# Three Fori loops of a convolution, attention and experts kernel written out

**Profile.** The page is one execution under the profiler, slowest core; times in us unless marked ns, Lnnn a source line. Parts: engine busy times, 40 slices in busy tenths (PEclk is TensorE's granted clock), DMA queues, the critical chain, the costliest instruction groups (busy, mean ns, idle before and its releaser), DMA issues. The chain is left out here.

```text
span 2126.7 us, 39735 instructions
## 1 busy us (share of the span) xinstructions
PE 1889.8 (89%) x12215; PEld 1303.6 (61%) x12215; DVE 1308.4 (62%) x4064; ACT 985.2 (46%) x1714; POOL 824.2 (39%) x1169
## 2 busy tenths in 40 slices
PE   6999999868998889888989860999999999999996
PEld 3676666642443434333434430898898888988985
DVE  3556666538777777787777827455555555454543
ACT  1454455514555555555555530544544454454430
POOL 2455555552333333333333322144434443444432
PEclk9999999978999999988989985999999999999997
DMA  2366555773543344444444312133423333333266
GB/s 66 102 219 214 197 197 197 247 247 83 137 122 110 110 121 127 112 127 110 110 118 139 103 50 96 33 61 67 90 43 82 67 71 60 65 69 66 41 157 209
DMA packets 181668, 246.92 MB, mean 116 GB/s; under 512 B 29197, under 2 KB 144406, under 8 KB 175383
## 3 DMA queue, kind: packets, MB, share of 16 engines
q1 hardware_dynamic: 155604, 210.74, 32.0%
q0 software_dynamic: 24576, 33.57, 9.5%
q10 hardware_dynamic: 1348, 0.93, 0.1%
HBM read 127.20 MB, written 117.44 MB: 115 GB/s over the span
## 5 line engine op out<-in xcount | busy, mean ns | idle before, releaser
L1088 DVE CUSTOM_DVE_ANT_0 sums_seen<-s_ps,future 128x512 bf16<-128x512 f32 (+3 forms) x1024 | 454.0, 487 | 140.8 <-PE s_ps L918 121.5
L1066 ACT ACTIVATE prob<-s_ps 128x512 f32<-128x512 f32 x640 | 363.9, 599 | 332.8 <-PE s_ps L934 327.9
L1230 POOL TENSOR_SCALAR_AFFINE_SELECT prob<-prob 128x256 f32<-128x256 f32 (+1 forms) x640 | 231.6, 363 | 500.1 <-ACT prob L1066 490.1
L1466 PE MATMUL out_ps<-w_part,h_part 128*128 128x256 f32 x3072 | 365.7, 280 | 10.7 <-DVE out_part L1611 10.7
L1450 PE MATMUL h_ps<-exT_part,w_part 128*128 128x512 f32 x1536 | 362.6, 396 | 9.0 <-DVE exT_part L1566 6.9
L1410 POOL DMA_INDIRECT acc<-out,rows x128 | 205.9, 1608 | 417.5 <-DVE out L1614 314.5
L1466 PEld LDWEIGHTS out_ps<-w_part,h_part 128*128 128x128 f32 x3072 | 358.2, 189 | 12.1 <-DVE out_part L1611 12.1
L918 PE MATMUL s_ps<-k_stack,q_stack 96*128 96x512 bf16 (+3 forms) x1024 | 266.7, 324 | 91.3 <-DVE mx L1088 78.3
L1450 PEld LDWEIGHTS h_ps<-exT_part,w_part 128*128 128x128 f32 x1536 | 288.8, 190 | 71.8 <-DVE exT_part L1566 7.5
L1511 ACT ACTIVATE h_raw<-h_ps,b 128x512 f32<-128x512 f32 x256 | 176.3, 689 | 312.2 <-PE h_ps L1450 189.5
L1590 DVE TENSOR_TENSOR h_part<-h_raw,h_part 128x512 fp32r<-128x512 f32 x256 | 177.3, 693 | 198.1 <-ACT h_part L1511 198.1
(11 more groups left out here) (182 smaller groups left out, 2311.4 us busy)
## 6 DMA issues: line engine op xcount, KB each, us to landing
qk_dram<-qk_parts SPq DMA_DIRECT2D x64, 384.0 KB, 3.3
q_stack<-qk_dram SPq DMA_DIRECT2D x32, 768.0 KB, 6.3
k_stack<-qk_dram SPq DMA_DIRECT2D x32, 768.0 KB, 8.5
qk_dram<-qk_parts SPq DMA_DIRECT2D x64, 256.0 KB, 3.4
v_dram<-v_out SPq DMA_DIRECT2D x16, 1024.0 KB, 5.6
v<-v_dram SPq DMA_DIRECT2D x16, 1024.0 KB, 5.7
w_raw<-in_W SPq DMA_DIRECT2D x16, 1024.0 KB, 5.9
x_in<-in_x SPq DMA_DIRECT2D x16, 512.0 KB, 6.2
```

Of the source, the lines that this page charges most:

```text
L1066: nc.scalar.activation(prob[:, j % SLOTS, f, :], s2_ps[:, (j * FILLS + f) % 2, :], ACT.Exp, scale=DK ** -0.5).then_inc(s.e_done, 1)
L1088: last = nc.vector.tensor_tensor_reduce(spare[2 * x + n][:, 0:size], s1_ps[:, x, col:col + size], keep.future[:, N - size:N], 1.0, MASKED, ...
L1230: nc.gpsimd.affine_select(out=block, in_=block, compare_op=ALU.is_ge, fill=0.0, base=0, pattern=[[0, len(cols)], [1, P]][2 - len(block.sha ...
L1466: mm = pe.matmul(out_ps[:, i % 2, 0:C], h1[g % 2][a][:, f, i * P:(i + 1) * P], w2[c][:, f, :], start=(f == 0 and j == 0), stop=(f == FB - ...
```

**Old kernel.**

- time, median of 3 runs: 2127.64 us (2123.15 to 2128.9)
- the profiled execution's own time: 2128.62 us
- its span in the profile: 2126.7 us
- granted TensorE clock, mean: 0.937
- TensorE busy / VectorE / ScalarE / GpSimd: 1889.8 / 1308.4 / 985.2 / 824.2 us
- instructions counted: 39735
- projection, start of one image's query and key split on VectorE to the next: 25.0 to 25.3 us inside the loop
- instruction fetch queues (q8, q14), packets and MB: 65 and 1.06; 75 and 0.61

**Computes.**

```python
def _L0_conv_ref(x, ...):                       # stage 1: non-local block
    theta = einsum('oc,bcn->bno', theta_w, xf) + theta_b      # 64 channels
    phi   = einsum('oc,bcn->bon', phi_w, xf) + phi_b[:, None]
    g     = einsum('oc,bcn->bno', g_w, xf) + g_b
    attn  = softmax(einsum('bno,bom->bnm', theta, phi), axis=-1)
    z = einsum('co,bno->bcn', w_w, einsum('bnm,bmo->bno', attn, g)) + w_b
    return batch_norm(z) + x
...
def _L1_attn_ref(x, w_qkv, b_qkv, w_out, b_out): # stage 2: 16 heads of 16
    qkv = x @ w_qkv + b_qkv
    scores = where(causal, q @ k.T * dk ** -0.5, -inf)
    return softmax(scores) @ v @ w_out + b_out
...
def _L1_ffn_ref(x, Wg, W1, b1, W2, b2):          # stage 3: 8 experts
    Sm = swapaxes(softmax(x @ Wg.T), 1, 2)
    G, I = top_k(Sm, 128)                        # 128 tokens per expert and image
    h1 = gelu(ex @ W1 + b1)
    return zeros.at[..., I].add(G[..., None] * (h1 @ W2 + b2))
...
x = _L0_conv_ref(x, ...)
t = _to_tokens(x)
t = t + _L1_attn_ref(_ln_t(t), ...)
t = t + _L1_ffn_ref(_ln_t(t), ...)
```

**Modification.** Each of the three loops is replaced by a Python loop that writes every image or expert out, on each engine that ran it. Every count that a wait compares with is thereby a constant. `wait_apart` adds its increment only where the count is no constant, which is nowhere any more, so its waits stand directly before the next instruction, which takes them over. The mathematics and the order of the work on each engine stay as they are.

```diff
--- before.py
+++ after.py
@@ -59,7 +59,8 @@
 def wait_apart(eng, sem, count, passed):
 
     eng.wait_ge(sem, count)
-    eng.sem_inc(passed, 1)
+    if not isinstance(count, int):
+        eng.sem_inc(passed, 1)
 
 
 def chain(eng, sem, per_pass, b, passed=None):
@@ -335,12 +336,8 @@
         def steps(step):
 
             def all_of(eng):
-                for b in range(XS):
-                    step(b, b, 1, True)
-                with eng.Fori(1, B // XS) as i:
-                    for slot in range(XS):
-                        step(XS * i + slot, slot, i + 1, True)
-                step(B - 1, (B - 1) % XS, B // XS + 1, False)
+                for b in range(B):
+                    step(b, b % XS, b // XS + 1, b < B - 1)
             return all_of
 
         @block.sync
@@ -368,11 +365,9 @@
             for b in range(XS + 1):
                 load(b, b % XS)
             store(0)
-            with sp.Fori(1, B // XS) as i:
-                for r in range(XS):
-                    b = XS * i + r - XS + 1
-                    load(b + XS, (r + 1) % XS)
-                    store(b)
+            for b in range(1, B - XS):
+                load(b + XS, (b + XS) % XS)
+                store(b)
 
             for i in range(4):
                 sp.wait_ge(parts_stored[i], STORED)
@@ -824,16 +819,9 @@
         def images(step, end):
 
             def all_of(eng):
-                for b in range(2):
+                for b in range(B):
                     for j in range(PAIRS):
-                        step(b, b, 1, j, True)
-                with eng.Fori(1, B // 2 - 1) as i:
-                    for slot in range(2):
-                        for j in range(PAIRS):
-                            step(2 * i + slot, slot, i + 1, j, True)
-                for b in range(B - 2, B):
-                    for j in range(PAIRS):
-                        step(b, b % 2, B // 2, j, b < B - 1)
+                        step(b, b % 2, b // 2 + 1, j, b < B - 1)
                 end()
             return all_of
 
@@ -1332,16 +1320,9 @@
         def experts(group):
 
             def all_of(eng):
-                for e in range(2):
+                for e in range(E):
                     for g in range(GROUPS):
-                        group(e, e, 1, g, 2)
-                with eng.Fori(1, E // 2 - 1) as i:
-                    for slot in range(2):
-                        for g in range(GROUPS):
-                            group(2 * i + slot, slot, i + 1, g, 2)
-                for e in range(E - 2, E):
-                    for g in range(GROUPS):
-                        group(e, e % 2, E // 2, g, min(2, GROUPS * (E - e) - 1 - g))
+                        group(e, e % 2, e // 2 + 1, g, min(2, GROUPS * (E - e) - 1 - g))
             return all_of
 
         def following(e, slot, turn, g, ahead=1):
@@ -1375,7 +1356,7 @@
                 sp.dma_start(out_v[b], t3T[b % 2][:, :, :]).then_inc(image_stored[b % 2], 16)
 
             load(0)
-            with sp.Fori(1, E) as e:
+            for e in range(1, E):
                 load(e)
             for b in range(B):
                 load_image(b)
```

**Estimate beforehand.** TensorE was taken to bound the expert stage, the TensorE-VectorE hand-over attention; 16.5 + 1 + 0.5 + 2 + 2 = 22 us, less some returning as waits, made 20.6 us less: 2107 us, range 2094 to 2120.

**Effect.** New time over old: 0.9753, so faster.

The changed kernel takes 2075.84 us in the median (2073.91 to 2076.89), against 2128.27 us for the kernel before in the same series. The ratio is 0.9753, 95% interval 0.9739 to 0.9767: 52 us less, where 20.6 us less was predicted.

A forecast was written before the change was run, and what follows sets the result against it.

The forecast's parts named there:

- The jump term: Attention loop: removing five jumps back at about 3.3 us each gives 16.5 us.
- The increment term: Dropped increments ahead of each maximum on VectorE: 10 ns on each of TensorE's 178 waits, 2 us.
- GpSimd has slack: Dropped increments on GpSimd: the engine has slack there; no gain of their own was put in the sum.
- Waits on registers: Attention's twelve images: register waits seem nearly free, 48.00 against 47.53 us; dropping them gives 1 to 3 us.
- Expert stage and projection: Jumps outside attention: one in the expert stage gives 1 us, three in projection 0.5 us at most.
- The case against: Straight code stalls on instruction fetch, ten 3.3 us stalls over twelve newly straight images: 2144 us; slower had chance 0.05.

**Why the prediction was wrong.**

The change was forecast to save 20.6 us, to 2107 us, with a range of 2094 to 2120. It saved 52 us and ended at 2075.84 us. The direction was right, and both sources of the gain were named; two terms of the sum were too small, the jumps by 10 us and the increments by about 20, each for a reason that can be named.

**The main cause.** Attention alone gave 49 us of the 52. With the attention loop as one single pass, and nothing else changed, the kernel took 2102.37 us against 2127.86: the five jumps back are 25.7 us (22 to 29). With the changed kernel's 640 increments between VectorE's wait and its maxima put back, it took 2095.9 us against 2075.84: the increments are 20 us by these times, and 23 us by the ratios of both kernels to the kernel before, since they ran on different chips. Together that is 46 to 49 us; the rest is split between the two other loops (1.8 us for experts and 0.65 us for projection in the traces) and what is too small to tell apart.

**The jump term, forecast at 5 x 3.3 = 16.5 us, is 26 us.** The prediction took two single images without a jump, 48.00 and 47.53 us, from one with a jump, 51.11 us. Both controls are among the long ones, and the second is not all written-out code, as it crosses the end of the loop at 1162 us. In the kernel with one single pass (the trace is of its fastest run, 2097.19 us), where no image has a jump, the same two images took 45.86 and 47.56 us, and its ten images from 656.51 to 1123.18 us lay between 45.72 and 47.60 us, the longer ones at a clock of 0.93 and the shorter at 0.95. The longer stretch settles the price. The same ten images, first with five jumps and then with none (start:end, length, busy time and count of TensorE, its weight loads, VectorE, ScalarE and GpSimd, granted clock, share and GB/s of the DMA engines):

```profile
659.12:1150.66 491.54, 436.82 (x3210) 198.05 (x3210) 375.38 (x1671) 266.32 (x481) 157.09 (x420) 0.92 0.42 119
```

```profile
656.51:1123.18 466.67, 426.82 (x3211) 195.10 (x3210) 374.26 (x1671) 266.14 (x480) 157.17 (x421) 0.94 0.45 126
```

That is 24.9 us, 5.0 us for a jump: 2.0 us of it is TensorE's matmuls at the lower clock (436.82 against 426.82 us busy), the other 3 us gaps. The 48.00 us image lies ahead of the first jump (670.7 us) and cannot carry any of its cost; why it took 2 us more than with one pass is open. How a jump leads to the lower clock can be seen around the first one. The windows of the kernel before are these:

```profile
666.00:671.40 5.40, 5.39 (x59) 2.78 (x58) 4.16 (x18) 4.02 (x7) 1.57 (x5) 1.00 0.02 2
671.40:674.00 2.60, 0.65 (x3) 0.10 (x1) 0.17 (x1) 1.41 (x4) 0.82 (x3) 1.00 0.92 315
674.00:676.00 2.00, 1.34 (x11) 0.43 (x11) 1.92 (x8) 0.60 (x1) 0.00 (x0) 0.97 1.09 307
676.00:679.40 3.40, 3.40 (x21) 1.21 (x18) 1.89 (x10) 1.19 (x2) 1.06 (x3) 0.52 1.02 270
679.40:682.00 2.60, 2.60 (x21) 1.25 (x21) 1.97 (x8) 1.30 (x3) 0.78 (x3) 1.00 0.43 114
```

VectorE stands still in the second window, TensorE runs dry for want of a free bank (0.65 of 2.60 us busy), and from 676 us on its clock is at 1.2 GHz for over 3 us. The page "TensorE: Matmul & The Clock Gate" of the Trainium skill (Part 1: The HAM clock gate) says that the clock is granted by how busy TensorE has lately been; the trace agrees in that the fall follows the gap. The moment of the standstill in the timeline:

```profile
673.83 0.42 DVE L1088 CUSTOM_DVE_ANT_0 sums_seen<-s_ps,future 128x256 bf16<-128x256 f32 x1 [2.65 <-issue]
...
674.66 0.39 PE L918 MATMUL s_ps<-k_stack,q_stack 96*128 96x512 bf16 x1 [2.62 <-DVE mx L1088]
```

VectorE waits 2.65 us for nothing that the profile shows, and TensorE 2.62 us for VectorE. The loop's own instructions and the instruction queue tell more. COMPARE_BRANCH is VectorE's jump, FUSED_REGOPS its next recorded instruction of the loop, and the last line is what an instruction queue moved between the two:

```profile
L830 DVEq COMPARE_BRANCH  x1: 74/74/74, 670.7 to 670.7; - x1
...
L830 PEldq FUSED_REGOPS  x1: 50/50/50, 670.8 to 670.8; - x1
...
L830 DVEq FUSED_REGOPS  x1: 110/110/110, 673.5 to 673.5; - x1
```

```profile
q14 instruction: 2, 0.02, 1.9%
```

TensorE, which jumped at 670.5 us, went on after 0.3 us, and so did ScalarE, GpSimd and SyncE. At all five jumps VectorE needed 2.8 to 3.1 us, and a packet of this queue began 1.0 to 1.3 us after its branch. The page "Runtime: NRT & Kernel Launch" of the Trainium skill, section "Instruction fetch mechanics", says that a taken branch out of the pages at hand forces a fetch before execution can go on. The trace agrees in this packet at every stop; that VectorE waits for just this packet is inferred. The loading of queries and keys at that moment (315 GB/s) does not stop VectorE by itself: with one single pass they are loaded as well, and VectorE's longest wait without a cause is 0.3 us.

Which engine stops goes with how many instructions it has in one pass, counted in the traces from jump to jump with register and semaphore instructions. With two images to a pass VectorE has 550, GpSimd 248, ScalarE 195 and TensorE 1427 with its matmuls, and VectorE alone stopped. With four images to a pass, VectorE with 1089, GpSimd with 494, ScalarE with 387 and TensorE with 2834 all stopped, for 2.5 to 4.0 us at each of the two jumps. From 653 to 1147 us instruction queue q8 moved one packet with two images to a pass, and 32 with four. That fits a body that stays at hand and one that has to be fetched again, if q8 is the queue of TensorE, which the profile does not say:

```profile
q8 instruction: 1, 0.02, 0.0%
```

```profile
q8 instruction: 32, 0.52, 0.4%
```

**The increment term, forecast at 2 us, is 20 to 23 us.** The prediction gave 10 ns to each of TensorE's 178 waits, a number that rested on no row, and argued that most of the wait is the maximum itself. The number of waits was near; the 10 ns was not. An increment behind a wait delays the start of the maximum by 0.16 us when VectorE has been waiting (0.57 against 0.41 us after the start of the product), and VectorE waits about 150 times. The increment itself takes 0.02 us; the rest of the delay passes before the maximum behind it starts. Part of each delay comes back to TensorE, which needs the bank: it waited for maxima 60.1 us in 162 waits with the increment behind the wait, and 48.1 us in 117 with the same increment ahead of it. Ahead of the wait it was nearly free, 2078.49 us, and on GpSimd it was free, 2074.42 us (both on one chip with the 2095.9 us). That GpSimd has slack was forecast and held.

**What the clock added.** TensorE did attention's same matmuls in 687.4 us busy instead of 708.6, with its mean granted clock up from 0.91 to 0.94. The prediction left the clock out, although its rows held 0.90 in the window with a jump and 0.93 in the others. The clock rose where the gaps of TensorE became fewer and shorter, so both terms came back larger: with one single pass attention's busy time fell from 708.6 to 699.4 us, and with the increments taken from ahead of VectorE's maxima from 700.1 to 687.4 us. That share, 21 of the 49 us, is read from the traces and no run isolates it.

**What held.** Waits on registers are almost free: one pass with register waits, 2102.37 us, is by the ratios to before (0.9879 and 0.9863) about 3 us above the kernel with all loops written out and its increments kept, and the intervals overlap. Expert stage and projection moved by 1.8 and 0.65 us, against 1 and 0.5 us forecast for their jumps. The case against, that straight code has to be fetched and stalls the engines, did not happen: in attention's trace after, VectorE no longer has any wait without a cause, where the longest had been 2.9 us.

Left open: where between 248 and 387 instructions a pass becomes too long on VectorE, ScalarE and GpSimd, and what else counts. In the expert loop ScalarE with 280 and VectorE with 342 instructions to a pass went on after about 0.3 us in the kernel before, and stopped for 2.8 and 3.1 us in the one with a single pass in attention, where the same code lies at another place. No run varies the place alone.

**What to carry to other kernels.**

Where two engines hand a few buffers to and fro, put nothing between a wait and the instruction that it releases: even a semaphore increment cost 20 us there, while ahead of the wait it was nearly free. To price something that recurs every few steps, compare long stretches with and without it, and not one step that holds it with one that does not: steps without any jump differed by almost 2 us among themselves. Count the instructions of a loop body for each engine before you trust a jump to be cheap. When a change closes gaps of TensorE, look at the granted clock in the rows and expect more back than the gaps alone.

**What the runs showed of the hardware.**

- A jump back held up an engine for 2.5 to 4.0 us or for 0.3 us. With two images to a pass only VectorE stopped (550 instructions to a pass; 2.8 to 3.1 us, five times); with four images TensorE, VectorE, ScalarE and GpSimd did.
- What a stop cost depended on the stage. In attention a jump cost 5.0 us. In the expert stage of the kernel before TensorE took 3.9 us from its jump to its next recorded instruction and sat idle for 2.1 us, and the expert was 1 us longer.
- Between the end of a wait and the start of a VectorE maximum, a semaphore increment cost 0.16 us. Ahead of the wait, 640 of them were within the spread of the runs.
- After a gap in which TensorE was busy for 0.65 of 2.60 us, its clock fell from 1.00 to 0.52 in the window that began 2 us later, and was back at 1.00 in the next.
